# All experts' gate and up weights resident, float32 down products, and slots one step deeper in a four-layer kernel

### What does this kernel compute?

```python
x = x + L0_xattn(layernorm(x), ctx, ...)      # attention over the context
x = x + L0_ffn(layernorm(x), ...)             # routed low-rank layer
x = x + L1_xattn(layernorm(x), ctx, ctx, ...) # grouped attention, 32 heads
x = x + L1_ffn(layernorm(x), ...)             # x is (16, 64, 512): 1024 tokens

def L1_ffn(x2):                               # the layer that the change touches
    g_s, u_s = split(x2 @ shared_w_gate_up.T)         # shared: 512 wide
    shared_out = silu(g_s) * u_s @ shared_w_down.T
    probs = softmax(x2 @ gate_w.T)                    # 16 experts
    topk_vals, topk_idx = top_k(probs, 2)
    topk_vals = topk_vals / sum(topk_vals)
    combine = sum(one_hot(topk_idx, 16) * topk_vals)
    gu = einsum('th,eih->eti', x2, w_gate_up)         # 16 x 256 x 512
    g, u = split(gu)
    out_e = einsum('eti,ehi->eth', silu(g) * u, w_down)   # 16 x 512 x 128
    return einsum('eth,te->th', out_e, combine) + shared_out
```

### What does the change do?

The gate and up weights of all 16 experts are loaded once, in 512 KB loads, into one tensor `GU`, in parts as the attention's buffers that lie under it come free, and the loop picks an expert's part by a register that ScalarE and GpSimd load from `tile_expert`. Per slot the sync queue loads the rows and the down weights. Down products are one float32 product of the weights as loaded, without halves; the activation's transpose is copied once (`AT`). The transpose of a slot's activation moves behind the next slot's gate and up products, and its down product a step later. VectorE evicts the results in place of ScalarE, and ScalarE still sends them. GpSimd runs a one-element product ahead of each subtraction. The last two shared parts' gate and up weights go to buffers of their own.

```diff
@@ -79,18 +79,26 @@
         lora_in = sb("lora_in", [P, HC, P + LORAS])
         lora_out = sb("lora_out", [P, D])
         br = sb("br", [P, LORAS])
-        w1q = sb("w1q", [P, HC, HEADS_PER_GROUP, P])
+        GU = sb("GU", [P, EXPERTS, W_GU])
+
+        def part_of_gu(first, count_):
+
+            return GU[:, first:first + count_, :].rearrange("p e n -> p (e n)")
+
+        Pb = part_of_gu(0, 4).rearrange("p (v a n) -> p v a n", v=2, a=4)
+        PT = part_of_gu(4, 4).rearrange("p (v a n) -> p v a n", v=2, a=4)
+        XN = part_of_gu(8, 2).rearrange("p (u n) -> p u n", u=4)
+        XNT = part_of_gu(10, 2).rearrange("p (u h t) -> p u h t", u=4, h=HC)
+        w1q = part_of_gu(12, 2).rearrange("p (h a n) -> p h a n", h=HC, a=HEADS_PER_GROUP)
+        w1o = part_of_gu(14, 2).rearrange("p (a n) -> p a n", a=HEADS_PER_GROUP)
         w1k = sb("w1k", [P, HC, P])
         w1v = sb("w1v", [P, HC, P])
-        w1o = sb("w1o", [P, HEADS_PER_GROUP, D])
         gate_t = sb("gate_t", [P, HC, EXPERTS])
 
         stats = sb("stats", [P, PAIRS, 6])
         mean_var = sb("mean_var", [P, PAIRS, 2])
         var_eps = sb("var_eps", [P, PAIRS])
         rstd = sb("rstd", [P, PAIRS])
-        XN = sb("XN", [P, 4, D])
-        XNT = sb("XNT", [P, 4, HC, P])
         XNTh = sb("XNTh", [P, PAIRS, HC, P], F32R)
         XNTl = sb("XNTl", [P, PAIRS, HC, P], F32R)
 
...
@@ -172,7 +178,10 @@
         tile_expert = sb("tile_expert", [1, SLOT_TILES], U32)
 
         RAW = 4
-        raw = [big[:, v].rearrange("p a n -> p (a n)") for big in (Pb, PT) for v in range(2)]
+        slot_rows_in = CTX[:, RAW:2 * RAW, :]
+        late_gu = [CTX[:, RAW + 2 * c:RAW + 2 * c + 2, :].rearrange("p a n -> p (a n)") for c in range(2)]
+        raw_down = [lora_in[:, :, :].rearrange("p h n -> p (h n)")[:, 0:D], lora_out[:, :],
+                    w1k[:, :, :].rearrange("p h n -> p (h n)"), w1v[:, :, :].rearrange("p h n -> p (h n)")]
         Yst = CTX[:, 0:RAW, :]
 
         XNT_rows = XNT[:, :].rearrange("p a h t -> p a (h t)")
...
@@ -252,11 +263,15 @@
         WEIGHED = 25
         SLOT_STEP, ROUTE_STEPS = 14, 18
 
-        def raw_gu(r):
-            return raw[r][:, D:D + W_GU]
+        def raw_gu(engine, base, s):
+
+            if s >= SLOT_TILES:
+                return late_gu[s - SLOT_TILES]
+            e = engine.value_load(tile_expert[0:1, ds(counter(base)(s), 1)], min_val=0, max_val=EXPERTS - 1)
+            return GU[:, ds(e, 1), :].rearrange("p o n -> p (o n)")
 
         def raw_dn(r):
-            return raw[r][:, D + W_GU:]
+            return raw_down[r]
 
         def slot_rows(list_, k):
 
@@ -277,7 +292,7 @@
             with engine.Fori(0, LAPS) as i:
                 for s in range(HEAD, HEAD + RAW):
                     step(i, s)
-            for s in range(HEAD + RAW * LAPS, SLOT_TILES + 3):
+            for s in range(HEAD + RAW * LAPS, SLOT_TILES + 4):
                 step(None, s)
 
 
@@ -285,8 +300,8 @@
         HALF_TILES = PAIRS // 2
         SHARED_UNITS = 2 * LATE
         WEIGHTS = SLOT_TILES + LATE
-        HEAD = RAW + 2
-        LAPS = (SLOT_TILES - HEAD) // RAW
+        HEAD = RAW + 3
+        LAPS = (SLOT_TILES - HEAD) // RAW - 1
 
         def count(base, p, each, c):
 
@@ -343,6 +358,23 @@
             for r in range(FILLS):
                 sp.dma_start(xs_fill[:, r], zeros[:, :].unsqueeze(1).broadcast_to([P, FILL, D])).then_inc(xs_filled, 16)
 
+            def load_gu(first, last):
+                for e in range(first, last):
+                    sp.dma_start(GU[:, e, :], io["w_all"][e][:, 0:W_GU]).then_inc(ld_gu, 16)
+
+            sp.wait_ge(c_wl, 1)
+            load_gu(14, 16)
+            sp.wait_ge(c_qps, PAIRS)
+            load_gu(12, 14)
+            sp.wait_ge(c_pt, UNITS * PAIRS)
+            load_gu(0, 4)
+            sp.wait_ge(c_pv, UNITS * PAIRS)
+            load_gu(4, 8)
+            sp.wait_ge(g_l, PAIRS)
+            sp.wait_ge(g_cp, PAIRS)
+            sp.wait_ge(g_lps, PAIRS)
+            load_gu(8, 12)
+
             sp.wait_ge(g_chain, WEIGHED + ROUTE_STEPS)
             sp.wait_ge(d_wl, 2)
 
@@ -354,17 +386,17 @@
                     w = io["w_all"][ds(e, 1)].rearrange("o p n -> (o p) n")
                 else:
                     w = io["w_all"][EXPERTS + 2 + s - SLOT_TILES]
-                if s >= RAW:
-                    sp.wait_ge(r_wlg, n(s - RAW + 1))
-                sp.dma_start(raw_gu(r), w[:, 0:W_GU]).then_inc(ld_gu[r], 16)
+                    sp.wait_ge(r_xt, s - 1)
+                    c = s - SLOT_TILES
+                    sp.dma_start(late_gu[c], w[:, 0:W_GU]).then_inc(ld_late[c], 16)
                 if s < SLOT_TILES:
                     if s >= RAW:
                         sp.wait_ge(r_xt, n(s - RAW + 1))
                     if s == 0:
                         sp.wait_ge(dispatched, 16 * TOP_K * PAIRS)
-                    sp.dma_start(raw[r][:, 0:D], slot_rows(io["xs"], n(s))).then_inc(ld_slots[r], 16)
+                    sp.dma_start(slot_rows_in[:, r, :], slot_rows(io["xs"], n(s))).then_inc(ld_slots[r], 16)
                 if s >= RAW:
-                    sp.wait_ge(r_wld, n(s - RAW + 1))
+                    sp.wait_ge(r_down, n(s - RAW + 1))
                 sp.dma_start(raw_dn(r), w[:, W_GU:W_COLS]).then_inc(ld_dn[r], 16)
 
             for s in range(HEAD):
@@ -512,16 +544,20 @@
 
 
             def split_gu(base, s):
-                v = s % 2
-                gp.wait_ge(r_whg, counter(base)(s + 1))
-                gp.tensor_tensor(Wl[:, v, 0:W_GU], raw_gu(s % RAW), Wh[:, v, 0:W_GU].bitcast(F32),
+                n, v = counter(base), s % 2
+                w_gu = raw_gu(gp, base, s)
+                gp.wait_ge(r_whg, n(s + 1))
+                gp.tensor_tensor(tick[:, s % RAW:s % RAW + 1], iota_k[:, 0:1], iota_k[:, 0:1], op=ALU.mult)
+                gp.tensor_tensor(Wl[:, v, 0:W_GU], w_gu, Wh[:, v, 0:W_GU].bitcast(F32),
                                  op=ALU.subtract).then_inc(r_wlg, 1)
 
-            with gp.Fori(0, WEIGHTS // RAW) as i:
+            gp.wait_ge(g_chain, WEIGHED + ROUTE_STEPS)
+            with gp.Fori(0, SLOT_TILES // RAW) as i:
                 for s in range(RAW):
                     split_gu(i, s)
-            for s in range(WEIGHTS // RAW * RAW, WEIGHTS):
+            for s in range(SLOT_TILES // RAW * RAW, WEIGHTS):
                 split_gu(None, s)
+            gp.wait_ge(r_wlg, WEIGHTS)
 
             for r in range(RAW):
                 gp.wait_ge(st_y[r], 16 * ((SLOT_TILES + RAW - 1 - r) // RAW))
@@ -707,14 +743,15 @@
                     act.wait_ge(d_acc, PAIRS * k + HALF_TILES)
                 act.activation(Ah2[:, (q + k) % 2, :], A22, ACT.Copy).then_inc(d_ah, 1)
 
-            def gu_high(base, s):
+            def gu_high(base, s, w_gu):
                 n, v = counter(base), s % 2
-                act.wait_ge(ld_gu[s % RAW], laps(base, s))
+                if s >= SLOT_TILES:
+                    act.wait_ge(ld_late[s - SLOT_TILES], 16)
                 if s < 2:
                     act.wait_ge(d_u, s + 3)
                 else:
                     act.wait_ge(r_gu, n(s - 1))
-                act.activation(Wh[:, v, 0:W_GU], raw_gu(s % RAW), ACT.Copy).then_inc(r_whg, 1)
+                act.activation(Wh[:, v, 0:W_GU], w_gu, ACT.Copy).then_inc(r_whg, 1)
 
             def slots_high(base, s):
                 act.wait_ge(r_xt, counter(base)(s + 1))
@@ -725,36 +762,33 @@
                 act.wait_ge(r_y, n(s + 1))
                 act.dma_start(slot_rows(io["ys"], n(s)), Yst[:, r, :]).then_inc(st_y[r], 16)
 
-            def result(base, s):
-                n, r = counter(base), s % RAW
-                act.wait_ge(r_down, n(s + 1))
-                if s >= RAW:
-                    act.wait_ge(st_y[r], laps(base, s - RAW))
-                act.activation(Yst[:, r, :], bank(6 + s % 2), ACT.Copy).then_inc(r_y, 1)
-
             def slot_step(base, s):
                 n, v = counter(base), s % 2
-                if 1 <= s <= SLOT_TILES:
-                    act.wait_ge(r_tr, n(s))
-                    act.activation(Ah[:, 1 - v, :], bank(3 - v)[:, 0:P], ACT.Copy).then_inc(r_ah, 1)
+                if s + 2 < WEIGHTS:
+                    w_gu = raw_gu(act, base, s + 2)
                 if s + 1 < SLOT_TILES:
                     slots_high(base, s + 1)
-                if s >= 3:
-                    store(base, s - 3)
-                if 2 <= s < SLOT_TILES + 2:
-                    result(base, s - 2)
                 if s < SLOT_TILES:
                     act.wait_ge(r_gu, n(s + 1))
                     act.activation(TH[:, v, :], bank(v)[:, 0:INTER], ACT.Tanh, scale=0.5).then_inc(r_th, 1)
+                if 1 <= s <= SLOT_TILES:
+                    act.wait_ge(r_tr, n(s))
+                    if s >= 3:
+                        act.wait_ge(r_down, n(s - 2))
+                    act.activation(AT[:, 1 - v, :], bank(3 - v)[:, 0:P], ACT.Copy).then_inc(r_at, 1)
                 if s + 2 < WEIGHTS:
```

(90 more changed lines are left out.)

### Where does the old version spend its time?

The page is one execution under the profiler, slowest core; times in us unless marked ns, Lnnn a source line. Parts: engine busy times, 40 slices in busy tenths (PEclk is TensorE's granted clock), DMA queues, the critical chain, the costliest instruction groups (busy, mean ns, idle before and its releaser), DMA issues.

```text
span 559.5 us, 10647 instructions
## 1 busy us (share of the span) xinstructions
PE 473.6 (85%) x3494; PEld 373.4 (67%) x3494; DVE 381.7 (68%) x777; ACT 253.4 (45%) x538; POOL 256.7 (46%) x227
## 2 busy tenths in 40 slices
PE   0689998999978789999999958999678888888993
PEld 0456766666746578888888638878566676666872
DVE  4667776777586567787777957554477777777367
ACT  0456656565633344454344305112266766665210
POOL 3365455555561363123332106148376666665460
PEclk9999999999999999999999986699799999999996
DMA  5920000004950000000000000035989999994373
GB/s 182 367 101 2 2 0 0 0 2 149 387 217 0 1 2 2 1 0 0 0 0 0 1 0 2 0 132 206 316 312 363 366 357 359 367 352 175 111 219 141
DMA packets 32078, 72.65 MB, mean 130 GB/s; under 512 B 4912, under 2 KB 5424, under 8 KB 31664
## 3 DMA queue, kind: packets, MB, share of 16 engines
q1 hardware_dynamic: 23984, 55.64, 27.6%
q0 software_dynamic: 2560, 8.39, 4.6%
q10 hardware_dynamic: 5504, 8.23, 3.9%
HBM read 49.44 MB, written 22.81 MB: 129 GB/s over the span
## 4 chain that ended last, share of the span: by engine, by line
PE 42%; issue 20%; DVE 17%; POOL 9%; ACT 8%; DMA 3%; DVEq 1%; SPq 0%; ACTq 0%; POOLq 0%
PE banks L1225 6%; PE banks L1379 5%; PE banks L1226 5%; PE banks L1227 5%; POOL PT L443 4%; DVE Wh L1166 3%; ACT SXh L721 3%; PE banks L1436 3%; POOL Pb L441 3%; POOL xs L510 3%; PE banks L1422 2%; PE banks L1570 2%; PE banks L1487 2%; DVE Vs L1187 2%; PE banks L1263 2%
## 5 line engine op out<-in xcount | busy, mean ns | idle before, releaser
L441 POOL TENSOR_TENSOR Pb<-Pb,rsums 128x512 f32<-128x512 f32 x32 | 34.9, 1090 | 58.2 <-DVE rsums L849 58.2
L1225 PE MATMUL banks<-Wh,SXh 128*128 128x256 f32 (+1 forms) x156 | 51.4, 330 | 6.9 <-DVE SXl L1105 6.1
L480 POOL TENSOR_TENSOR XNTh<-KTh,block_mask 128x512 fp32r<-128x512 f32 x16 | 16.7, 1044 | 80.8 <-DVE KTl L937 80.8
L517 POOL TENSOR_TENSOR Wl<-Pb,Wh 128x1024 fp32r<-128x1024 f32 x17 | 40.6, 2389 | 24.8 <-ACT Wh L717 24.7
L844 DVE TENSOR_REDUCE neg_max<-banks 128x1 f32<-128x512 f32 x64 | 41.1, 684 | 14.6 <-PE banks L1263 14.6
L1226 PE MATMUL banks<-Wl,SXh 128*128 128x256 f32 (+1 forms) x156 | 48.6, 311 | 0.0
L517 POOL TENSOR_TENSOR Wl<-PT,Wh 128x1024 fp32r<-128x1024 f32 x16 | 38.7, 2419 | 21.4 <-ACT Wh L717 21.4
L1227 PE MATMUL banks<-Wh,SXl 128*128 128x256 f32 (+1 forms) x156 | 48.4, 310 | 0.0
L653 ACT ACTIVATE PT<-banks 128x512 f32<-128x512 f32 x32 | 19.1, 598 | 55.2 <-PE banks L1422 55.2
L565 ACT ACTIVATE Pb<-banks,neg_max 128x512 f32<-128x512 f32 x32 | 22.0, 688 | 41.9 <-DVE neg_max L844 41.9
L1225 PEld LDWEIGHTS banks<-Wh,SXh 128*128 128x128 f32 x156 | 30.3, 194 | 11.3 <-DVE SXl L1105 7.0
(11 more groups left out here) (217 smaller groups left out, 1348.7 us busy)
## 6 DMA issues: line engine op xcount, KB each, us to landing
Pb<-in_w_all SPq DMA_DIRECT2D x17, 512.0 KB, 5.5
xs<-zeros SPq DMA_DIRECT2D x8, 1024.0 KB, 14.1
PT<-in_w_all SPq DMA_DIRECT2D x16, 512.0 KB, 5.2
ys<-CTX ACTq DMA_DIRECT2D x31, 256.0 KB, 5.0
Pb<-in_w_all SPq DMA_DIRECT2D x17, 256.0 KB, 4.3
Pb<-xs SPq DMA_DIRECT2D x16, 256.0 KB, 5.6
PT<-in_w_all SPq DMA_DIRECT2D x16, 256.0 KB, 4.3
PT<-xs SPq DMA_DIRECT2D x15, 256.0 KB, 5.3
```

The source lines that it names most:

```text
L441: gp.tensor_tensor(p_rows(n, 0), p_rows(n, 0), rsums[:, 2 * n:2 * n + 1].broadcast_to([P, D]), op=ALU.mult).then_inc(a_norm, 1)
L517: gp.tensor_tensor(Wl[:, v, 0:W_GU], raw_gu(s % RAW), Wh[:, v, 0:W_GU].bitcast(F32), op=ALU.subtract).then_inc(r_wlg, 1)
L1225: pe.matmul(out, lhs_h, rhs_h, start=first, stop=False)
```

### How long did it take before?

| | |
|---|---|
| median of 3 runs | 560.66 us (559.25 to 561.1) |
| the profiled execution's own time | 561.23 us |
| its span in the profile | 559.5 us |
| TensorE matmul busy, of the span | 473.6 us (85%) |
| VectorE, ScalarE, GpSimd busy | 381.7, 253.4, 256.7 us |
| slots' stretch, 400 to 510 us: TensorE, VectorE, ScalarE, GpSimd busy | 89.97, 77.73, 73.77, 71.54 us |
| the same stretch: DMA busy share, rate, granted clock | 0.96, 350 GB/s, 0.98 |
| TensorE idle ahead of the 31 transposes of the activation (L1570), for VectorE | 20.9 us |
| VectorE idle ahead of slot 0's down split (at 394.97 us), for its load | 5.21 us |

### What was predicted before the run?

A new loop through the rows' load was taken to set the slots' pace, 3.57 us a slot. Gains of 3 (loop), 2 (first five slots) and 3 (start), less 2 (end), made 6 us, less 1: 556 us, 80% range 546 to 566.

### Faster or slower?

New time over old: 1.0042, so close to no change.

The changed kernel takes 563.57 us (median of 20 runs, 558.85 to 568.22) against 560.66 us before (median of 20). The ratio is 1.0042 with a 95% interval of 1.0024 to 1.006: slower by 0.4%, where 556 us was forecast. The ratio leaves out the run of 568.22 us, which was in a slower state of the chip. The profiled execution has a span of 560.9 us, 1.4 us more than before.

A forecast was written before the change was run, and what follows sets the result against it.

The forecast's parts named there:

- fuller steps: In the sum of the forecast: 1 us taken off the 6 us gain because the steps are fuller.
- the loop that ate the gain: Slots' loop through down product, down load and rows' load: 7.1 us for two steps, 3.57 a slot, 3 us over 26 slots.
- the loss at the end: Behind the slots: the end loses 2 us, where the last shared weights are fetched late.
- From the down load's issue to that of the rows: Sync queue in the slots' loop: 1.18 us from issue to issue, with the register load between.
- From the rows' issue to the turn that needs them: Slots' loop: the rows take 2.7 us at best to land; the slower case had 3.7 us.
- TensorE's part: Slots' loop: 3.1 us of TensorE work within the 7.1 us for two steps, beside 0.15 us of semaphore, an estimate.
- The first five slots: Start of the slots' loop: these slots' rows need no wait behind a down load, which gives 2 us.
- The start: First slot: starts 3 us sooner, since VectorE no longer holds the shared sums behind a down load.
- DMA and the wait for the activation: Slots' loop before: DMA 0.96 full and TensorE waiting 0.67 us a slot for the activation; both limits go.
- TensorE's work: Slots' loop: TensorE's own work goes from 3.0 us to 3.0 to 3.3 us a slot.
- The float32 product: Down product in the slots' loop: one float32 product of 1.03 us replaces three that took 0.70 us.
- The gain of a kernel without the latency loop: If TensorE's work set the pace, 31 slots give back 12 to 18 us; if the loop doesn't bind, near 546 us.

### Why the time went up by 0.4% and not down by 0.8%

The forecast was 556 us (546 to 566): 6 us won in sum, less 1 for fuller steps. Measured was 563.57 us. The forecast named the loop that ate the gain, but counted it as 3 us faster than before where it was 2.5 us slower, and it put the loss at the end at 2 us where it was 5.5.

**The main cause.** The change takes load off DMA (busy share 0.96 to 0.65 in the slots' stretch of 110 us), VectorE (busy 77.73 to 56.48 us) and ScalarE (73.77 to 58.62), but it puts the loads of the slots' rows into a loop of latency. They are issued by the sync queue behind the previous slot's down weights, and these now wait for a down product two steps later than what they waited for before. In the changed kernel 30 slots take 109.49 us (109.87 before), the sync queue's down load waits 61.9 us in 29 times for a down product, and TensorE waits 22.2 us in 23 times for rows. With the rows' load issued ahead of the down load in the changed kernel, and nothing else changed, the same 30 slots take 86.56 us, and the kernel 540.47 us, 0.9634 of the time before. So the gain of 22.9 us that the change holds was given up by the order of two loads. The Trainium skill, page "DMA: Bandwidth & Descriptors", section "Anatomy of one DMA — SWDGE (gpsimd) path", says that a wait for a semaphore happens on the issuing sequencer before dispatch; the trace agrees, as from slot 7 on each rows' load starts 1.05 to 1.52 us behind the down load. The one at 445.07 us goes into a buffer whose last reader, a turn, had started at 433.05.

**The loop's length was under-sized.** This is the step that failed most. The loop was forecast as 7.1 us for two slots, 3.57 a slot against 3.68 before, and so as 3 us won over 26 slots. In the trace the loop takes 7.48 us for two slots in the mean. From slot 6 to slot 30 a slot takes 3.75 us against 3.64 before, so these 24 slots lost 2.5 us. Two terms had been taken from the best case. From the down load's issue to that of the rows it is 1.33 us in the mean and not 1.18; in the kernel before, too, this step takes 1.18 to 1.52 us where the program loops, and the shortest was taken. From the rows' issue to the turn that needs them (the four transposes of a slot's rows) it is 2.96 us and not 2.7, the best landing of before. TensorE's part was right: 3.1 us and 0.15 for a semaphore were put down, and it is 3.19 us from the turn to the down load's issue. The 0.15 had no row behind it; in the trace the down load is issued 0.18 us after the record of the down product ends (443.39 to 443.57). The first five slots gave 1.0 us where 2 were counted on, and the last step gave 1.8 that were not in the sum, so that all slots together gave 0.4 us and not 5.

The Trainium skill, page "DMA: Bandwidth & Descriptors", section "Anatomy of one DMA — SWDGE (gpsimd) path", puts a transfer at 2.0 us fixed and the bytes at 436 GB/s, for loads issued by GpSimd. By that, an estimate, 256 KB take 2.6 us; the trace has 2.5 to 4.0 us for these loads of the sync queue, 2.9 in the median.

**The end was under-sized, and a term of it was missing.** Forecast were 2 us lost by the late fetch of shared weights. That fetch is issued 2.7 us before slot 30's products and lands after 5.0. The halves are made only then, TensorE stands still for 3.37 us, and the shared products start 6.03 us after slot 30 instead of 3.51: 2.52 us. Then the granted clock is 0.55 for 3.8 us, near the lower of its two levels, 1.2 and 2.4 GHz, and the first shared unit takes 7.16 us and not 5.56: 1.60 us more, a term that the forecast did not have. The remaining 1.4 us of the end lie behind this unit: the next unit starts 1.43 us after it and not 0.68, since two down products of the deeper pipeline now stand between them, and for the other 0.7 us no cause was sought. With the first late load issued 107 us sooner, the wait shrank to 0.81 us, the unit took 5.6 us at full clock, and the kernel gained 3.6 us (ratio 0.9978 in place of 1.0042). With only the order of the rows' load changed the same pair came again, a wait of 3.00 us and then a granted clock of 0.59; with both changes neither did, and the kernel took 535.13 us. The Trainium skill, page "TensorE: Matmul & The Clock Gate", section "What's actually happening", says that activity releases a throttle and the idle array falls back to half speed; the stretch of 0.55 that follows the standstill, and is absent without it, agrees.

**The start was right in size, and its reason was wrong.** 3 us sooner was forecast, since VectorE no longer holds the shared sums behind a down load. From the issue of the first rows to slot 0's first product it is 5.42 us instead of 8.44. But with VectorE's split moved out of the way in the kernel before, this stretch was still 8.29 us, while ScalarE waited 8.32 us for slot 1's gate and up weights. In the changed kernel these weights are there, and ScalarE makes slot 0's first half at 394.21 us, 0.7 us behind the start of the turn. By the traces that gives the 3 us; no run tests it alone. The time of the kernel with the split moved (556.38 us, a single run, against 559.68) is lower by 3.3 us, but that lead stood at 3.2 us before the moved code ran. The 0.7 us by which the changed kernel issues its first rows sooner also lie ahead of the slots: the expert numbers are made at 369.70 us instead of 370.36, and between the traces that point moves by 5 us.

**What was right, and what by size only.** DMA and the wait for the activation did cease to be limits. TensorE's work was put at 3.0 to 3.3 us a slot; freed of the loop it is 2.89. The float32 product had been priced at 1.03 us, and its record does show that (8.2 us for 8 of them), but it holds TensorE for only 0.86 us: with no wait in the way, the transposes behind a product at 443.36 us start at 444.22. The gain of a kernel without the latency loop was put too low: 12 to 18 us in the slots (the stated 3.0 to 3.3 us against 3.68 make 12 to 21), where 30 slots gave 23.3 (109.87 to 86.56), and near 546 us in all, where it took 540.47.

In sum, by the traces: 3.7 us sooner at slot 0, 0.4 won in the slots, and 5.5 lost behind them, which makes 1.4 us more.

### What carries over to other kernels?

A queue that issues loads in order passes every wait on to the loads behind it: when a change moves the event that frees one buffer to a later step, find every load issued behind that one and sum its loop (event, issues, landing, work up to the event again) with median landings and the issue times of the looped code, not the best ones. Where busy shares all fall and the time stays, look for an engine that waits a little each time, here 1 us 23 times. Put a load whose data is known from the start early, into a buffer that is idle: a late one costs its wait, and the low clock after it as well.

### What did the runs show of the hardware that was not expected?

- A standstill of 3.37 us cost 1.60 us more at a granted clock of 0.55 over the next 3.8 us, and one of 3.00 us was followed by 0.59 over 3 us, while 22.2 us of standstill in 23 pieces of at most 1.9 us left the clock at 0.99 over the slots (1.00 with one such wait).
- One float32 product of 128x512 holds TensorE for 0.86 us (443.36 to the turn at 444.22, in the kernel whose rows' load goes first), 0.16 us more than three float32r products of that size in the kernel before (431.38 to the turn at 432.08). The union of its two records, 1.02 us, overstates that.
